# A macaron block on one core: the last batch's second FFN in two halves of tokens, and part of its projections moved to the wait ahead

### What does this kernel compute?

```python
def ffn(x):                       # 128 -> 512 -> 512 -> 512 -> 128
    h = silu(x @ w1.T * s1) * (x @ w2.T * s2)
    h = gelu(h @ h1.T * sh1)
    h = gelu(h @ h2.T * sh2)
    return h @ w3.T * s3

def attn(x):
    n = layernorm(x, ln1_w, ln1_b)
    q, k = l2norm(silu(n @ Wq)), l2norm(silu(n @ Wk))    # 8 heads of 128
    v = silu(n @ Wv); beta = sigmoid(n @ Wb); alpha = sigmoid(n @ Wa)
    # S_t = a_t (I - b_t k k^T) S_{t-1} + b_t v k^T ; o_t = S_t^T q_t
    o = gdn_recurrence(q, k, v, alpha, beta) @ Wo
    x = x + o
    h = layernorm(x, ln2_w, ln2_b)
    return x + gelu(h @ W1 + b1) @ W2 + b2

x = x + 0.5 * ffn(layernorm(x))
x = x + attn(layernorm(x))
x = x + 0.5 * ffn(layernorm(x))
```

### What does the change do?

Three things, all for the last batch, B - 1:

1. Its eight value projections, two in each step of the recurrence of batch B - 2, stand behind that recurrence: five ahead of the MLP's transposes of batch B - 2 and three behind them. `place`, which numbers the projections, follows.
2. Two chunks of its key-query products (c = 0 and 1) stand ahead of the FFN of batch B - 2 instead of one, and chunks 2 and 3 go between its slots 0 to 3. The loads of the queries of chunks 0 and 1 are issued earlier, and one semaphore stands for two chunks. `move` and `carry` stand behind `decayed_q`.
3. After step 1 of its own recurrence the batch is cut in two parts of two chunks. Layernorm, MLP and second FFN of the first part run between and behind the recurrence's steps 2 and 3; those of the second part run between the first part's FFN slots and behind them. Instructions over 512 tokens become two over 256. The output is stored in two parts.

```diff
 def place(b, c, i):
+    if b == B - 1:
+        return 4 * c + STEP_ORDER.index(i) if i < 4 else 4 * NC + 2 * c + i - 4
     return ALONE.index((c, i)) if b == 0 else 6 * c + STEP_ORDER.index(i)
...
+PARTS = (range(0, NC // 2), range(NC // 2, NC))
...
 # sync
+                    if b == B - 1 and c > 1:
+                        q_load(b, c - 2)
                 blocks(b, NC - 1), blocks_in(b)
                 q_store(b, NC - 2)
-                for c in range(NC - 1):
+                for c in range(2 if b == B - 1 else 0, NC - 1):
                     q_load(b, c)
...
-            P(B - 1), back(B - 1), scaled_rows(B - 1), store(B - 2), store(B - 1)
-            sp.wait_ge(st_out, B * 16)
+            P(B - 1), back(B - 1), scaled_rows(B - 1), store(B - 2)
+            for a in range(2):
+                store(B - 1, PARTS[a], B - 1 + a)
+            sp.wait_ge(st_out, B * 16 + 16)
...
 # vector
+            def SP_tail(s):
+
+                first, second = PARTS
+                SP_first(s, None), SP_step(s, None, 1)
+                rhs(s, 2, 0), rhs(s, 2, 1)
+                LN_M_moments(s, s, first), LN_M_inverse(s, first), LN_M_rows(s, first)
+                new_state(s, 2, 0), new_state(s, 2, 1), attended(s, 2)
+                rhs(s, 3, 0), rhs(s, 3, 1)
+                M_result(s, s, first), LN_F2(s, first), attended(s, 3)
+                LN_M_moments(s, s + 1, second), gating("f2", s, 0, first)
+                LN_M_inverse(s + 1, second), gating("f2", s, 1, first)
+                LN_M_rows(s + 1, second), gating("f2", s, 2, first), gating("f2", s, 3, first)
+                M_result(s, s + 1, second), LN_F2(s + 1, second)
+                gating("f2", s + 1, 0, second), gating("f2", s + 1, 1, second)
+                result("f2", s, x2, first)
+                gating("f2", s + 1, 2, second), gating("f2", s + 1, 3, second)
+                result("f2", s + 1, x2, second)
...
-            decayed_q(B - 1, 0, 0), decayed_q(B - 1, 0, 1)
+            for c in range(2):
+                decayed_q(B - 1, c, 0), decayed_q(B - 1, c, 1)
             for o in range(KB):
                 gating("f2", B - 2, o)
-            for c in range(1, NC):
+            for c in range(2, NC):
                 decayed_q(B - 1, c, 0), decayed_q(B - 1, c, 1)
+            move(B - 1), carry(B - 1)
...
 # scalar, end of SP
-                M_input(s), M_gelus(s)
+                    M_input(s)
+                else:
+                    silu(p, 0, 4), silu(p, 0, 5), silu(p, 1, 4), silu(p, 1, 5), silu(p, 2, 4), M_input(s)
+                    silu(p, 2, 5), silu(p, 3, 4), silu(p, 3, 5)
+                M_gelus(s)
+
+            def SP_tail(s):
+
+                first, second = PARTS
+                SP_first(s, None), SP_step(s, None, 1, None)
+                solved(s, 2, 0), solved(s, 2, 1), M_input_part(s, first)
+                output_T(s, 2, 0), output_T(s, 2, 1), M_gelus_part(s, first)
+                solved(s, 3, 0), solved(s, 3, 1), output_T(s, 3, 0), output_T(s, 3, 1)
+                input_T("f2", s, first), silus_F("f2", s, ALL, first)
+                gelus2("f2", s, 0, first), M_input_part(s + 1, second), gelus2("f2", s, 1, first), M_gelus_part(s + 1, second)
+                gelus3("f2", s, 0, first), gelus3("f2", s, 1, first)
+                input_T("f2", s + 1, second), silus_F("f2", s + 1, ALL, second)
+                gelus2("f2", s + 1, 0, second), gelus2("f2", s + 1, 1, second)
+                gelus3("f2", s + 1, 0, second), gelus3("f2", s + 1, 1, second)
...
 # tensor, SP_first and SP_step
-                if p is not None:
+                if p is not None and p < B - 1:
                     proj(p, 0, 4), proj(p, 0, 5)
...
 # tensor, SP_last
-                if f1 is None and p is not None:
+                if f1 is None:
                     keys_keys(p, NC - 1, 0), keys_keys(p, NC - 1, 1)
+                    proj(p, 0, 4), proj(p, 0, 5), proj(p, 1, 4), proj(p, 1, 5), proj(p, 2, 4)
...
                 else:
+                    proj(p, 2, 5), proj(p, 3, 4), proj(p, 3, 5)
                     pe.wait_ge(s_xa, s * NC + NC)
                     M_up(s, None), M_down(s, p)
-                    if p is not None:
-                        keys_queries(p, 0, 0), keys_queries(p, 0, 1)
+                    for c in range(2):
+                        keys_queries(p, c, 0), keys_queries(p, c, 1)
...
+            def SP_tail(s):
+
+                first, second = PARTS
+                SP_first(s, None), SP_step(s, None, 1, None)
+                state_keys(s, 2, 0), state_keys(s, 2, 1)
+                pe.wait_ge(j_act, s * NA + NA)
+                pe.wait_ge(j_dve, s * ND + ND)
+                solve(s, 2, 0), solve(s, 2, 1), state_queries(s, 2, 0), state_queries(s, 2, 1)
+                update(s, 2, 0), update(s, 2, 1), M_T_part(s, first)
+                output(s, 2, 0), output(s, 2, 1), M_up_part(s, first), attend(s, 2)
+                state_keys(s, 3, 0), state_keys(s, 3, 1), M_down_part(s, first)
+                solve(s, 3, 0), solve(s, 3, 1), state_queries(s, 3, 0), state_queries(s, 3, 1)
+                output(s, 3, 0), output(s, 3, 1), attend(s, 3)
+                input_T("f2", s, first)
+                for o in range(KB):
+                    if o == 1:
+                        pe.wait_ge(s_xa, s * NC + NC)
+                    layer1("f2", s, o, first)
+                for k in range(FFN_SLOTS):
+                    if k == 4:
+                        M_T_part(s + 1, second)
+                    if k == 6:
+                        M_up_part(s + 1, second)
+                    if k == 9:
+                        M_down_part(s + 1, second)
+                    if k == 4 * KB:
+                        input_T("f2", s + 1, second)
+                    if k == 4 * KB + 1:
+                        layer1("f2", s + 1, 0, second)
+                    if k == 4 * KB + 2:
+                        pe.wait_ge(F["f2"]["g3"], s * KB + KB)
+                        layer1("f2", s + 1, 1, second)
+                    slot("f2", s, k, first)
+                layer1("f2", s + 1, 2, second), layer1("f2", s + 1, 3, second)
+                pe.wait_ge(F["f2"]["sc"], s + 2)
+                for k in range(FFN_SLOTS):
+                    slot("f2", s + 1, k, second)
```

More of the change, by code:

```diff
@@ L42 @@
 ALL = range(KB)
+WHOLE = range(NC)
 FFN_SLOTS = 5 * KB
+PARTS = (range(0, NC // 2), range(NC // 2, NC))
 JOIN_SLOTS = [6, 9, 12, 16]
@@ L54, in place, with rows_ready, span, tokens @@
 def place(b, c, i):
+    if b == B - 1:
+        return 4 * c + STEP_ORDER.index(i) if i < 4 else 4 * NC + 2 * c + i - 4
     return ALONE.index((c, i)) if b == 0 else 6 * c + STEP_ORDER.index(i)
+def rows_ready(b, g):
+    last = place(b, g, 3) if g < NC else place(b, NC - 1, 1)
+    return 6 * NC * b + last + 1
+def span(chunks):
+    return slice(chunks[0], chunks[-1] + 1)
+def tokens(chunks):
+    return slice(C * chunks[0], C * chunks[-1] + C)
 def at_end(b, c):
@@ L564, in SP @@
                         mask(s, p, c)
-                M_residual(s)
+                if p is None:
+                    for a in range(2):
+                        M_residual(s, s + a, PARTS[a]), M_bias(s + a, PARTS[a])
+                    return
+                M_residual(s, s)
                 if p is not None:
@@ L599, in rsqrt, with moments @@
                                              ).then_inc(done, 1)
-            def moments(s, b, x, eps=EPS_LN):
-                for c in range(NC):
+            def moments(s, b, x, eps=EPS_LN, chunks=WHOLE):
+                k = span(chunks)
+                for c in chunks:
                     last = dve.bn_stats(s.st[:, c, :], x[:, c, :])
@@ L636, in LN_F1, with LN_F2 @@
                 layernorm(ln_f["f1"], b, xin, xin)
[L638 to L655, removed]
+            def LN_F2(n, chunks=WHOLE):
+                dve.wait_ge(m_x2, n + 1)
+                layernorm(ln_f["f2"], n, x2, xn, chunks)
@@ L656, in gating, with LN_M_moments, LN_M_inverse, LN_M_rows @@
+            def LN_M_moments(b, n, chunks=WHOLE):
+                dve.wait_ge(s_xa, b * NC + chunks[-1] + 1)
+                moments(ln_m, n, xa, EPS_LN, chunks)
+            def LN_M_inverse(n, chunks=WHOLE):
+                inverse(ln_m, n, chunks)
+            def LN_M_rows(n, chunks=WHOLE):
+                dve.wait_ge(m_xab, n + 1)
+                normed(ln_m, n, xa, xa, chunks)
+            def gating(n, b, o, chunks=WHOLE):
+                f, k = F[n], tokens(chunks)
                 dve.wait_ge(f["gate"], b * 2 * KB + 2 * o + 2)
@@ L1020, in _, with input_T, silus_F @@
             result("f2", B - 2, x2)
[L1021 to L1024, removed]
+            SP_tail(B - 1)
         @block.scalar
         def _(act):
-            def input_T(n, b):
+            def input_T(n, b, chunks=WHOLE):
+                k = tokens(chunks)
                 act.wait_ge(F[n]["tr"], b + 1)
-                act.activation(xT[:, :], bank[0][:, :], ACT.Copy).then_inc(F[n]["xT"], 1)
```

(54 more changed lines are left out.)

162 lines of the change are left out of this document (92 added, 70 removed).

### What did one profiled run look like?

How to read it: one execution, slowest core, us unless ns; L and a number is a source line. 1 busy time by engine, 2 the same in 40 slices (tenths; PEclk the granted TensorE clock), 3 DMA queues, 4 the chain that set the end, 5 groups by cost and what they waited for, 6 DMA issues and landing times.

```text
span 1450.9 us, 24752 instructions
## 1 busy us (share of the span) xinstructions
PE 1386.9 (96%) x9600; PEld 943.4 (65%) x9600; DVE 832.8 (57%) x2440; ACT 666.4 (46%) x1122; POOL 565.0 (39%) x641
## 2 busy tenths in 40 slices
PE   7998999999999999999999999999999999889968
PEld 3455776567866578566865678665885668656934
DVE  3467487564864467744775648645677437652330
ACT  2467466225662366425662256623664256622222
POOL 0038043841448134560438414481345604383000
PEclk9999799999999999999999999999999999889979
DMA  5130244731554235731446315542357314453000
GB/s 178 42 105 15 57 106 99 131 85 48 138 102 103 52 84 124 131 88 37 108 99 131 85 45 134 107 103 56 84 125 138 76 35 107 106 80 85 8 1 8
DMA packets 359542, 124.97 MB, mean 86 GB/s; under 512 B 325280, under 2 KB 340352, under 8 KB 359424
## 3 DMA queue, kind: packets, MB, share of 16 engines
q1 hardware_dynamic: 359424, 123.38, 37.3%
HBM read 79.58 MB, written 43.76 MB: 85 GB/s over the span
## 4 chain that ended last, share of the span: by engine, by line
PE 81%; DVE 7%; issue 5%; POOL 3%; ACT 2%; DMA 1%; SPq 0%; DVEq 0%; POOLq 0%; ACTq 0%
PE bank L1283 26%; PE bank L1389 9%; PE bank L1312 5%; PE bank L1446 4%; PE bank L1291 4%; PE bank L1473 4%; PE bank L1482 4%; PE bank L1414 3%; PE bank L1429 3%; PE bank L1463 3%; PE bank L1454 3%; PE bank L1437 3%; PE bank L1667 2%; PE bank L1676 2%; POOL blkT L542 1%
## 5 line engine op out<-in xcount | busy, mean ns | idle before, releaser
L1283 PE MATMUL bank<-big,h 128*128 128x512 f32 x992 | 443.6, 595 | 0.0
L1283 PEld LDWEIGHTS bank<-big,h 128*128 128x128 f32 x992 | 182.7, 190 | 202.8 <-issue 200.4
L496 POOL TENSOR_TENSOR rnorm<-ssq,mhalf 128x16 f32<-128x16 f32 (+1 forms) x35 | 84.1, 2403 | 487.5 <-DVE ssq L757 487.5
L1389 PE MATMUL bank<-wqkv,nT 128*128 128x512 f32 x336 | 162.0, 601 | 0.0
L542 POOL TENSOR_TENSOR blkT<-blkT,blkP 128x31 f32<-128x31 f32 (+15 forms) x248 | 135.2, 545 | 19.4
L539 POOL TENSOR_TENSOR blkP<-blkA,blkT 128x31 f32<-128x31 f32 (+15 forms) x248 | 130.2, 525 | 31.3 <-DMA blkA<-blocks_out 12.5
L1312 PE MATMUL bank<-xT,w 128*128 128x512 f32 x256 | 119.7, 613 | 8.8 <-DVE big L658 4.6
L1048 ACT ACTIVATE big<-bank,cols 128x512 f32<-128x512 f32 x64 | 43.0, 687 | 138.4 <-PE bank L1283 100.5
L1055 ACT ACTIVATE big<-bank,cols 128x512 f32<-128x512 f32 x64 | 43.1, 686 | 125.6 <-PE bank L1283 125.6
L871 DVE TENSOR_TENSOR MT<-bank,MT 128x512 f32<-128x512 f32 x56 | 38.6, 691 | 103.9 <-PE bank L1429 103.9
L1312 PEld LDWEIGHTS bank<-xT,w 128*128 128x128 f32 x256 | 47.6, 196 | 65.1 <-issue 48.5
(11 more groups left out here) (216 smaller groups left out, 2447.9 us busy)
## 6 DMA issues: line engine op xcount, KB each, us to landing
rows_or_g<-g_rows SPq DMA_DIRECT2D x28, 512.0 KB, 5.1
q_rows<-mid SPq DMA_DIRECT2D x28, 512.0 KB, 5.0
QET<-q_rows SPq DMA_DIRECT2D x112, 128.0 KB, 4.3
k_rows<-R SPq DMA_DIRECT2D x27, 512.0 KB, 2.7
KT<-k_rows SPq DMA_DIRECT2D x108, 128.0 KB, 3.7
sgf<-e_rows SPq DMA_DIRECT2D x21, 512.0 KB, 4.9
blocks_out<-R SPq DMA_DIRECT2D x128, 32.0 KB, 1.7
blkA<-blocks_out SPq DMA_DIRECT2D x8, 512.0 KB, 3.9
```

The source lines that it names most:

```text
L496: pool.tensor_tensor(rnorm[:, heads_of], ssq[:, heads_of], mhalf[:, :].to_broadcast([128, heads_of.stop - heads_of.start]), ALU.pow).then_ ...
L1283: last = pe.matmul(bank[bk + i][:, :], w[:, k, 128 * o:128 * o + 128], src[:, k, :], start=(k == 0), stop=(k == KB - 1))
L1389: pe.matmul(bank[4 + n % 2][:, :], nT[:, 128 * c:128 * c + 128], wqkv[:, i // 2, 512 * (i % 2):512 * (i % 2) + 512], start=True, stop=True ...
```

### What were the times without the change?

| what | value |
|---|---|
| median of three runs | 1455.09 us |
| the profiled execution: time, span | 1452.58 us, 1450.9 us |
| granted TensorE clock, mean | 0.978 |
| TensorE busy (matmul) | 1386.9 us, 96% of the span |
| VectorE, ScalarE, GpSimd busy | 57%, 46%, 39% |
| TensorE busy, clock, from 1260 to 1280 us | 11.12 of 20 us, 0.69 |
| TensorE busy, clock, from 1360 to 1380 us | 18.98 of 20 us, 1.00 |
| TensorE busy, clock, from 1380 to 1400 us | 10.91 of 20 us, 0.74 |
| TensorE busy, clock, from 1400 to 1420 us | 14.89 of 20 us, 0.74 |
| TensorE busy, clock, from 1420 to 1440 us | 20.00 of 20 us, 1.00 |

### Faster or slower?

The kernel now needs 1.7% less time.

The changed kernel takes 1430.93 us (median of four runs, 1429.08 to 1432.01) against 1454.88 us before. The ratio is 0.9834 with a 95% interval of 0.9817 to 0.9851: 21.7 to 26.6 us less. The profiled execution has a span of 1428.1 us against 1450.9 us.

A forecast was written before the change was run, and what follows sets the result against it. The prediction took TensorE to bound the kernel, starved in two stretches near the end. From 1455.1 us it took 9 us for the first stretch and 13 us for the second, giving 1433 us, range 1426 to 1443.

The forecast's parts named there:

- Work and columns: Behind the last recurrence: TensorE's work stays the same in columns when the last batch is cut in halves.
- What the last stretch had to lose: Behind the last recurrence: 20 us of idle and clock loss, 14.5 us idle in four waits and 6 us of clock.
- What the halves give back: Last batch: about 6 us of 20 us return as gating behind Newton steps, copies, a second gating start and some clock.
- The first stretch: Recurrence, MLP and FFN of batch B - 2: moved value projections and key-query products gain together about 9 us.
- The MLP's term: MLP of batch B - 2: at full clock, 3 us gained, about 1 us given back to three projections behind the transposes.
- The query products: Two key-query products, 1.8 us, move from the full FFN of batch B - 2 into the wait for the second layernorm.
- The way to slower that was named: VectorE runs the halves' layernorms too early, four chains of some 5.5 us stay exposed, silus delay the MLP: 1461 us; slower 0.03.
- The values' silus: ScalarE's eight silus around the MLP's input of batch B - 2 hold up the MLP, as part of the slower case.

### Why was the prediction right, and where its terms were off?

The prediction gave 1433 us with a range of 1426 to 1443 us; 1430.93 us was measured. The main cause of the gain is the last batch's halves: from the first solve of its recurrence to the end the kernel took 111.3 us before and 92.7 us after, 18.7 of the 24.7 us that the two traces differ by behind the start of the recurrence of batch B - 2, and with the halves alone the kernel took 1438.1 us, 16.1 us less. What went is idle time of TensorE, 14.47 us in four waits before against 2.78 us in five after, and the clock that was lost behind the waits.

**Work and columns.** The prediction said that TensorE's work stays the same when instructions over 512 tokens become two over 256. It does: the 32 slot matmuls of the last FFN took 27.5 us whole, and the second half's 32 took 13.8 us, so 27.6 us for both halves, with twice the weight loads, which overlap.

**What the last stretch had to lose.** The prediction put it at 20 us, 14.5 us idle and 6 us of clock. This held. The kernel before, with nothing changed but dummy matmuls in its two last waits, gained 4.1 us (2.3 to 6.5) although it did more work, with its MLP layer still 1.8 us slower than at full clock. The dummies left the layernorms as long as they were, so the 4.1 us are clock; both numbers together are the 6 us.

**What the halves give back.** The prediction let about 6 us of the 20 us come back as new waits and lost clock, added 0.5 us for the smaller last store, and wrote 13 us net. Its own terms make 14.5 us. The term itself was mis-sized: the new waits are 2.78 us, none of them over 1.32 us, and the granted clock stayed at 1.00 in the changed kernel's profile. The longest is the one for the first half's gating (VectorE's product behind the gate layer) behind the Newton steps of the second half's layernorm. Of the 18.7 us, 11.7 us are idle time, some 5.6 us clock, 1.1 us a shorter end and 0.3 us shorter waits for the right-hand sides inside the recurrence (1.1 us in three waits before, 0.75 us in two after). With the halves alone the same wait, 1.33 us, was followed by half clock once, and that trace needs 1.7 us more: this gain stands near an edge.

**The first stretch.** The prediction counted 9 us: 5.5 us of value projections out of the recurrence of batch B - 2, 2 us net in that batch's MLP, 1.8 us of query products out of its FFN. With the value projections and query products moved and the last batch left whole, the kernel took 1448.35 us, 5.8 us less (3.1 to 6.5). With the halves in both kernels the same two moves are worth 7.2 us (1438.10 against 1430.93 us). The MLP's term is right in size, as from its transposes to its end it fell from 12.1 to 10.3 us. The rest came short for one reason: the prediction took a stretch in which TensorE never waits to be one in which TensorE alone sets the pace, less 1.4 us for small waits.

- In the recurrence 6.9 us of projections left, and its steps became 1.4 to 1.7 us shorter each, but for one, which stayed as long as it was: in it TensorE now waits for the keys of batch B - 1. Their way to memory and back (store 2.7 us, load 3.7 us, medians of the profile's page) did not get shorter. The wait was 1.5 us in the changed kernel's profile, where the MLP's transposes start 4.6 us earlier behind the first solve. In three other traces of kernels with the value projections moved it was 2.1 to 2.2 us, the clock fell behind it, and the transposes start only 2.3 us earlier. That the keys' transfers set this wait was read from the releaser named in the rows, not tested.
- The query products were worth what the prediction said: with the value projections in their old place, the stretch from the first slot of the FFN of batch B - 2 to the first join took 24.27 us, against 26.05 us in three kernels with the old order, 1.78 us less. Together with the value projections it took 25.00 and 25.42 us, as a new wait stood in it, so 0.7 and 1.2 us of the 1.8 us came back.
- That wait is for the inverted blocks, which the first join needs and which GpSimd works on for 38 us in small steps. Counted from the first solve of the recurrence, that chain starts 4.7 us earlier than before, and no more, and the slots now reach the join before it is ready: 0.47 us of waiting in the changed kernel, 0.88 us with the last batch whole. With the gate layer ahead of it sped up by dummy matmuls, the wait grew to 2.44 us, and the kernel took 1433.2 us, no less than the changed kernel. So further speed on TensorE in front of that join was worth nothing; the wait points to the inversion and its transfers, and no run made those faster. With the joins put off by up to two slots as well, that wait went, a wait of 1.95 us for copies between the joins took its place, and the kernel took 1434.3 us.
- The gate layer of batch B - 2 (the first layer of its second FFN) took 7.8 us in the profile before and 9.26 us after, behind 5.66 idle us. Two kernels with the old order of work took 9.46 and 9.49 us there. So the 1.4 us are not shown to be an effect of the change, and the two profiles may understate its gain by as much.

So the total was right partly by luck, as errors of opposite sign met: the halves gave 3 to 5.7 us more than forecast, the first stretch 2 to 3 us less.

**The way to slower that was named**, four exposed layernorm chains of 5.5 us, did not come about (its 1461 us had no sum beside it): three chains are hidden, by steps 2 and 3 of the recurrence and by the first half's slots, and of the one left 1.32 us shows. The values' silus held up nothing: the wait ahead of the last six projection records before the transposes was 1.06 us, inside a wait of 5.58 us that was there before, and the transposes start 7.4 us behind the end of the recurrence's last output projection (attend) in both profiles.

The Trainium skill, page "TensorE: Matmul & The Clock Gate", section "Part 1: The HAM clock gate", says that the gate has two rates, falls back to the lower one when the array has been idle, and that the same kernel gets a different number of slow matmuls from run to run. The traces agree, with 7.8, 9.46 and 9.49 us for one and the same gate layer behind the same work.

### What carries over to other kernels?

The end of a pipeline, where the last item has nothing to overlap with, can be made its own pipeline by cutting the item in halves, if an instruction of half the size costs half the time: check that on the rows first (here 13.8 us for each half's slots against 27.5 us). To what each removed wait is worth, add the half clock behind it; dummy matmuls in the wait measure that cheaply (4.1 us here). And before counting work that leaves a busy stretch as gain, find the next longest chain there (a transfer, an inversion on another engine) and how much slack it has: the gain is capped by that slack, and work moved out beyond it only turns into a wait, which may then cost the clock as well.

### What did the runs show of the hardware?

A short wait can cost more than itself. The wait for the inverted blocks of 0.47 us cost nothing more; one of 2.44 us was followed by half clock that cost 4.2 us. In between the traces differ: behind the wait of 1.32 to 1.33 us in the last batch the clock stayed full in four traces and fell in one (4.67 us in place of 3.62 us for 16 records); behind the wait for the keys it stayed full at 1.50 us and fell at 2.09, 2.19 and 2.21 us.

The wait that stayed, for the second layernorm of batch B - 2, is longer than that of the last batch, and VectorE is slower there. In the kernel before, the same four instructions on the same tiles took 2.67 us while GpSimd ran the inversion, and 1.11 us while it was idle:

```profile
1282.36 2.67 DVE L623 TENSOR_SCALAR rows_or_g<-x,lnf_mean,lnf_rs 128x128 f32<-128x128 f32 x4
...
1403.26 1.11 DVE L623 TENSOR_SCALAR rows_or_g<-x,lnf_mean,lnf_rs 128x128 f32<-128x128 f32 x4
```

From the end of the MLP to the transposes it is 9.75 us there and 6.00 us in the last batch; in the changed kernel the first of these took 9.24 us, the four instructions in it 2.51 us. The Trainium skill, page "GPSIMD Engine Reference", section "1. Specifications", says that GpSimd shares its SBUF interfaces with VectorE, with contention for VectorE instructions in a 2-port mode or with two SBUF inputs. The rows agree that VectorE is slower beside a working GpSimd; in which mode these instructions ran the trace does not show, and no run here took GpSimd's work away to test it.

The place of one and the same mark, counted from a trace's start, is no constant: the first solve of batch B - 2 stood at 1186.9 to 1194.3 us in eight executions of kernels that do the same work up to there. Differences of a few us are therefore read between two marks inside each trace, not from its start.
